# Blocks of V as the stationary operand in a recurrence, with its gates as columns and its data kept on the chip

### What does this kernel compute?

```python
x = x + gcn(layernorm(x))            # four graph convolutions
xi, xg, xo = (layernorm(x) @ U + b for the gates i, c, o)
def step(carry, xs):                  # 3125 times
    h, c = carry
    i_t = sigmoid(xi_t + h @ V_i)
    g_t = tanh(xg_t + h @ V_c)
    o_t = sigmoid(xo_t + h @ V_o)
    c_new = h * c + i_t * g_t
    h_new = o_t * tanh(c_new)
    return (h_new, c_new), h_new
x = x + hs
x = x + gat(layernorm(x))            # graph attention
x = x + moe(layernorm(x))            # 8 experts, 2 chosen
```

### What does the change do?

In a step, 32x32 column blocks of V (128 rows, 32 columns) are the stationary operand and one column of H is the moving one, so each gate lands in PSUM as a column, and both transposes go. The state is handled in two halves, a and b: each has its scan, its tanh and its H, and the products with half a may start before half b is there. ScalarE reads PSUM, in the order LO (half a of i and c), HI (half b), OG (gate o). The input part is computed transposed by a new phase into SBUF (`preT`) and put into PSUM for two steps at a time by a product with the identity (`seed`); the fillers are 14. The states stay in SBUF (`hist`), where the add phase takes them.

```diff
-STEPS = 4
+STEPS = 2
...
+PLACE = ((0, 0), (1, 0), (0, 1), (1, 1), (2, 0), (2, 1))
+def cell_phase(nc, io, dr, preT):
...
+                for r, (n, j) in enumerate(parts):
+                    pe.wait_ge(emptied, i * R + r + 1)
+                    for k in range(2):
+                        last = nc.tensor.matmul(prod[:, j, 0:HALF], U[:, k, j, :], xT[:, k, n * HALF:(n + 1) * HALF],
+                                                start=(k == 0), stop=(k == 1))
+                    last.then_inc(prod_ready, 1)
...
+            def finish(i):
+                for r, (n, j) in enumerate(parts):
+                    dve.wait_ge(prod_ready, i * R + r + 2)
+                    nc.vector.tensor_scalar(preT[:, j, bass.ds(i * BL + n * HALF, HALF)], prod[:, j, 0:HALF], bcol[:, j:j + 1],
+                                            None, ALU.add).then_inc(emptied, 1)
+            normalize(0, True)
+            with dve.Fori(0, GROUPS - 1) as i:
+                normalize(i + 1, False)
+                finish(i)
+            finish(GROUPS - 1)
...
+def scan_phase(nc, io, dr, preT, hist):
...
         @block.scalar
         def _(act):
             with act.Fori(0, LOOPS) as i:
                 for b in range(SLOTS):
                     t = i * SLOTS + b + 1
-                    act.wait_ge(gt_ready, t)
-                    nc.scalar.activation(AB[:, :, 0:5:4], GT[:, :].rearrange("p (a b) -> p a b", a=2)[:, :, 0:64:32], ACT.Tanh)\
-                        .then_inc(ig_ready, 1)
-                    act.wait_ge(ot_ready, t)
-                    nc.scalar.activation(O[:, :], OT[:, 0:64:32], ACT.Tanh)
-                    act.wait_ge(c_ready, t)
-                    nc.scalar.activation(Tc[:, :], C[:, 1:6:4], ACT.Tanh).then_inc(tc_ready, 1)
+                    now = slice(b % STEPS, 2 * STEPS, STEPS)
+                    act.wait_ge(lo_ready, t)
+                    nc.scalar.activation(AB[:, 0, :, 0], LO[:, b // STEPS, now], ACT.Tanh).then_inc(iga_ready, 1)
+                    act.wait_ge(hi_ready, t)
+                    nc.scalar.activation(AB[:, 1, :, 0], HI[:, b // STEPS, now], ACT.Tanh).then_inc(igb_ready, 1)
+                    act.wait_ge(o_ready, t)
+                    nc.scalar.activation(O[:, :], OG[:, b // STEPS, now], ACT.Tanh)
+                    act.wait_ge(ca_ready, t)
+                    nc.scalar.activation(Tc[:, 0:1], C[:, 0, 1:2], ACT.Tanh).then_inc(ta_ready, 1)
+                    act.wait_ge(cb_ready, t)
+                    nc.scalar.activation(Tc[:, 1:2], C[:, 1, 1:2], ACT.Tanh).then_inc(tb_ready, 1)
...
             with dve.Fori(0, LOOPS) as i:
                 for b in range(SLOTS):
                     t = i * SLOTS + b + 1
-                    dve.wait_ge(gi_ready, t)
-                    nc.vector.transpose(GT[:, :], GI[:, b % 2, 0:128]).then_inc(gt_ready, 1)
-                    dve.wait_ge(o_ready, t)
-                    nc.vector.transpose(OT[:, :], OG[:, b % 2, 0:64]).then_inc(ot_ready, 1)
-                    dve.wait_ge(ig_ready, t)
-                    nc.vector.tensor_tensor_scan(C[:, :], A, B, 1.0, ALU.add, ALU.mult).then_inc(c_ready, 1)
+                    dve.wait_ge(w_ready, t)
+                    dve.wait_ge(iga_ready, t)
+                    nc.vector.tensor_tensor_scan(C[:, 0, :], AB[:, 0, 0, :], AB[:, 0, 1, :], 1.0, ALU.add, ALU.mult)\
+                        .then_inc(ca_ready, 1)
+                    dve.wait_ge(igb_ready, t)
+                    nc.vector.tensor_tensor_scan(C[:, 1, :], AB[:, 1, 0, :], AB[:, 1, 1, :], 1.0, ALU.add, ALU.mult)\
+                        .then_inc(cb_ready, 1)
+                    dve.wait_ge(ta_ready, t)
+                    nc.vector.scalar_tensor_tensor(H[:, b, 0:1], O[:, 0:1], 1.0, Tc[:, 0:1], ALU.add, ALU.mult).then_inc(ha_ready, 1)
+                    dve.wait_ge(tb_ready, t)
+                    nc.vector.scalar_tensor_tensor(H[:, b, 1:2], O[:, 1:2], 1.0, Tc[:, 1:2], ALU.add, ALU.mult).then_inc(hb_ready, 1)
+                    dve.wait_ge(ha_ready, t + 1)
+                    dve.wait_ge(hb_ready, t + 1)
+                    nc.vector.tensor_tensor(AB[:, :, 0, 1], H[:, b, :], C[:, :, 1], ALU.mult).then_inc(w_ready, 1)
                     if b % STEPS == 0:
-                        dve.wait_ge(H_free[b // STEPS], i + 1)
-                    dve.wait_ge(tc_ready, t)
-                    nc.vector.scalar_tensor_tensor(H[:, b, :], O[:, :], 1.0, Tc[:, :], ALU.add, ALU.mult).then_inc(h_ready, 1)
-                    dve.wait_ge(h_ready, t + 1)
-                    nc.vector.tensor_tensor(A[:, 1:6:4], H[:, b, :], C[:, 1:6:4], ALU.mult).then_inc(w_ready, 1)
+                        nc.vector.tensor_copy(stage[:, 1 - b // STEPS, :, :], preT[:, :, bass.ds(i * SLOTS + b + STEPS, STEPS)])\
+                            .then_inc(staged, 1)
+                nc.vector.tensor_copy(hist[:, bass.ds(i * SLOTS, SLOTS), :], H[:, :, :])
         @block.tensor
         def _(pe):
-            pe.wait_ge(cleared, 2)
+            pe.wait_ge(made, 2)
+            pe.wait_ge(cleared, 1)
             pe.wait_ge(V_ready, 2)
+            def seed(side):
+                for bank, j in banks:
+                    for q in range(4):
+                        nc.tensor.matmul(bank[32 * q:32 * q + 32, side, 0:2 * STEPS], ident[:, 32 * q:32 * q + 32],
+                                         stage[:, side, j:j + 2, :], start=True, stop=False, tile_position=(0, 32 * q),
+                                         skip_group_check=True)
+            def add(bank, j, b, k):
+                for g in range(2):
+                    col = g * STEPS + b % STEPS
+                    gate, half = PLACE[j + g]
+                    for q in range(4):
+                        c = q * 192 + gate * 64 + half * 32
+                        last = nc.tensor.matmul(bank[32 * q:32 * q + 32, b // STEPS, col:col + 1],
+                                                V[:, k, c:c + 32], H[:, (b - 1) % SLOTS, k:k + 1],
+                                                start=False, stop=(k == 1), tile_position=(0, 32 * q), skip_group_check=True)
+                return last
             for _ in range(20):
                 nc.tensor.matmul(junk[:, :], warm[:, 0:P], warm[:, :], start=True, stop=True)
+            pe.wait_ge(staged, 1)
+            seed(0)
             with pe.Fori(0, LOOPS) as i:
                 for b in range(SLOTS):
-                    if b % STEPS == 0:
-                        pe.wait_ge(stage_in[b // STEPS], i * 16 + 16)
-                    parts = ((GI, 0, 128, gi_ready), (OG, 128, 64, o_ready))
-                    for dst, c, w, _s in parts:
-                        for q in range(4):
-                            c0 = (b % STEPS) * 768 + q * G + c
-                            last = nc.tensor.matmul(dst[32 * q:32 * q + 32, b % 2, 0:w], first[:, :],
-                                                    stage[:, b // STEPS, c0:c0 + w], start=True, stop=False,
-                                                    tile_position=(0, 32 * q))
+                    t = i * SLOTS + b + 1
+                    pe.wait_ge(ha_ready, t)
+                    add(LO, 0, b, 0)
+                    add(HI, 2, b, 0)
+                    pe.wait_ge(hb_ready, t)
+                    add(LO, 0, b, 1).then_inc(lo_ready, 1)
+                    add(HI, 2, b, 1).then_inc(hi_ready, 1)
+                    add(OG, 4, b, 0)
+                    add(OG, 4, b, 1).then_inc(o_ready, 1)
                     if b % STEPS == STEPS - 1:
-                        last.then_inc(stage_used, 1)
+                        pe.wait_ge(staged, i * 2 + b // STEPS + 2)
+                        seed(1 - b // STEPS)
                     for _ in range(FILL):
                         nc.tensor.matmul(junk[0:32, 0:FW], warm[:, 0:32], warm[:, 0:FW], start=True, stop=True)
-                    pe.wait_ge(h_ready, i * SLOTS + b + 1)
-                    h = H[:, (b - 1) % SLOTS, :]
-                    for dst, c, w, ready in parts:
-                        for k in range(2):
-                            for q in range(4):
-                                last = nc.tensor.matmul(dst[32 * q:32 * q + 32, b % 2, 0:w],
-                                                        h[:, k:k + 1].to_broadcast([P, 32]),
-                                                        V[:, k, q * G + c:q * G + c + w], start=False, stop=(k == 1),
-                                                        tile_position=(0, 32 * q))
-                        last.then_inc(ready, 1)
...
-def add_phase(nc, io, dr):
+def add_phase(nc, io, dr, hist):
...
-            pe.sem_inc(h_used, RING)
             pe.wait_ge(made, 2)
-            with pe.Fori(0, GROUPS) as i:
-                for u in range(RING):
-                    t = i * RING + u
-                    pe.wait_ge(res_ready, t + 1)
-                    pe.wait_ge(h_in[u], i * 16 + 16)
-                    for k in range(2):
```

(248 more changed lines are left out.)

7 lines of the change are left out of this document (2 added, 5 removed).

### What does the profiler show before the change?

How to read it: one execution, slowest core, us unless ns; L and a number is a source line. 1 busy time by engine, 2 the same in 40 slices (tenths; PEclk the granted TensorE clock), 3 DMA queues, 4 the chain that set the end, 5 groups by cost and what they waited for, 6 DMA issues and landing times. The chain is left out here.

```text
span 10032.3 us, 477972 instructions
## 1 busy us (share of the span) xinstructions
PE 7241.0 (72%) x206726; PEld 5832.7 (58%) x206726; DVE 4742.3 (47%) x18327; ACT 2703.5 (27%) x11093; POOL 1882.0 (19%) x1158
## 2 busy tenths in 40 slices
PE   3343289878888888888888888888888882156578
PEld 1000044467777777777777777777777771033356
DVE  4444200244444444444444444444444445699722
ACT  2232101022222222222222222222222222244312
POOL 2666600016664000000000000000000001155400
PEclk7555599899999999999999999999999995577779
DMA  5111177551111000000000000000000005522210
GB/s 189 5 5 4 3 277 260 188 196 2 2 2 2 2 2 2 2 2 2 2 2 2 2 2 2 2 2 2 2 2 2 2 2 186 122 89 87 70 59 24
DMA packets 369587, 455.10 MB, mean 45 GB/s; under 512 B 270598, under 2 KB 317790, under 8 KB 345522
## 3 DMA queue, kind: packets, MB, share of 16 engines
q1 hardware_dynamic: 227600, 321.53, 10.7%
q0 software_dynamic: 128768, 84.96, 5.5%
q10 hardware_dynamic: 13184, 48.21, 1.2%
HBM read 333.86 MB, written 120.68 MB: 45 GB/s over the span
## 5 line engine op out<-in xcount | busy, mean ns | idle before, releaser
L982 PE MATMUL sc_GI<-sc_V,sc_H 128*32 128x128 f32 x50048 | 2013.8, 279 | 1023.8 <-DVE sc_H L947 1022.0
L982 PEld LDWEIGHTS sc_GI<-sc_V,sc_H 128*32 128x32 f32 x50048 | 1175.2, 109 | 1401.6 <-DVE sc_H L947 1399.7
L975 PE MATMUL sc_junk<-sc_warm 128*32 128x64 bf16 x50048 | 1970.0, 193 | 0.0
L936 DVE STREAM_TRANSPOSE sc_GT<-sc_GI 128x128 f32<-128x128 f32 x3128 | 991.4, 317 | 1790.9 <-PE sc_GI L982 1786.6
L905 ACT ACTIVATE sc_AB<-sc_GT 128x4 f32<-128x4 f32 x3128 | 656.0, 210 | 4193.7 <-DVE sc_GT L936 4193.7
L975 PEld LDWEIGHTS sc_junk<-sc_warm 128*32 128x32 bf16 x50048 | 1755.7, 98 | 0.0
L982 PE MATMUL sc_OG<-sc_V,sc_H 128*32 128x64 f32 x50048 | 1271.7, 219 | 1.8 <-issue 1.8
L968 PE MATMUL sc_GI<-sc_stage,sc_first 128*32 128x128 f32 x25024 | 1265.9, 274 | 0.0
L982 PEld LDWEIGHTS sc_OG<-sc_V,sc_H 128*32 128x32 f32 x50048 | 1099.7, 110 | 1.9 <-issue 1.9
L323 POOL MEMSET ad_ident<- 128x128 f32 x1 | 0.2, 204 | 5105.2 <-POOLq L81 5105.2
L947 DVE SCALAR_TENSOR_TENSOR sc_H<-sc_O,sc_Tc 128x2 f32<-128x2 f32 x3128 | 504.2, 161 | 899.4 <-ACT sc_Tc L911 897.7
(11 more groups left out here) (215 smaller groups left out, 6507.0 us busy)
## 6 DMA issues: line engine op xcount, KB each, us to landing
gc_cnt<-s_count SPq DMA_DIRECT2D x100, 1600.0 KB, 6.8
s_count<-n_zeros ACTq DMA_DIRECT2D x25, 1600.0 KB, 37.6
s_countT<-sc_zeros POOLq DMA_DIRECT2D x25, 1600.0 KB
mx_cnt<-s_count SPq DMA_DIRECT2D x25, 1600.0 KB, 6.8
ga_ct<-s_countT SPq DMA_DIRECT2D x125, 320.0 KB, 3.0
ga_wh<-s_wh SPq DMA_DIRECT2D x125, 128.0 KB, 2.8
sc_stage<-s_pre SPq DMA_DIRECT2D x782, 12.0 KB
s_hT<-sc_H SPq DMA_DIRECT2D x782, 4.0 KB
```

The lines of the kernel that those rows point to most:

```text
L936: nc.vector.transpose(GT[:, :], GI[:, b % 2, 0:128]).then_inc(gt_ready, 1)
L975: nc.tensor.matmul(junk[0:32, 0:FW], warm[:, 0:32], warm[:, 0:FW], start=True, stop=True)
L982: last = nc.tensor.matmul(dst[32 * q:32 * q + 32, b % 2, 0:w], h[:, k:k + 1].to_broadcast([P, 32]), V[:, k, q * G + c:q * G + c + w], star ...
```

### How long did it take before?

| what | value |
|---|---|
| time, median of two runs | 10035.97 us |
| profiled execution: its own time, its span | 10033.87 us, 10032.3 us |
| TensorE matmuls busy | 7241.0 us (72%) |
| TensorE weight loads busy | 5832.7 us (58%) |
| VectorE busy | 4742.3 us (47%) |
| ScalarE busy | 2703.5 us (27%) |
| GpSimd busy | 1882.0 us (19%) |

### Did it help?

New time over old: 1.0624, so slower.

| | before | after |
|---|---|---|
| time, median of two runs | 10035.97 us | 10662.24 us (10661.04 to 10663.43) |
| ratio, 95% interval | | 1.0624 [1.0578, 1.067] |
| profiled execution: its own time, its span | 10033.87, 10032.3 us | 10663.43, 10661.9 us |
| first to last update of H, 3128 steps | 2080.0 to 8272.7: 1.98 us a step | 2061.3 to 8913.2: 2.19 us a step |
| granted clock, 4000 to 8000 us | 1.00 | 0.50 |

The kernel is 6% slower, not 9% faster. First the timeline of a step of the kernel after, beside the earlier trace rows; the columns are the same.

A forecast was written before the change was run, and what follows sets the result against it. The recurrence was taken as the bound: 3128 steps of 1.96 us, 6131 of 10036 us. A 1.69 us step saves 845 us, plus 60 us outside the loop, giving 9130 us, 8 times in 10 between 8750 and 10350.

The forecast's parts named there:

- The transpose leaves the ring: In each step, engines wait on each other from H to next H; the 0.32 us transpose and its hand-off go.
- one-column pairs are cheap: TensorE's gate products: 96 pairs of load and multiply a step for 32, taken at 8 ns each.
- a smaller risk: TensorE's clock: single columns keep the array less busy, with 14 fillers for 16; no size or chance of its own.
- The strongest way to the other side: TensorE's pairs can't beat 12.7 to 14 ns: step about 2.14 us, kernel some 10,550 us; no chance of its own.
- Staging, seeds and copies in idle time: In the step loop: staging, seeds and copies to the history fall into idle time, adding nothing.
- 60 us outside the loop: Add and input stages: 60 us saved in all, including the add stage no longer waiting 26 us for h.

### Why the prediction failed

**The main cause.** The kernel is slower because TensorE ran the steps at half the clock: 0.50 from 4000 to 8000 us, where the kernel before had 1.00. The steps cost 6852 us where they cost 6193 before (first to last update of H), 659 us more; the stages just before and behind them gave some 36 us back, and the kernel lost 626. At the full clock the changed steps do gain. With a burst of fillers put ahead of every 136 steps, the steps behind a burst ran at 1.00 and took 1.60 us, against 1.96 before; then the clock fell, with TensorE busy, and they took 2.17 on average again (10784.03 us in all). And one run of the changed steps, with 20 matmuls like the old gate matmuls as fillers, took 2.19 us a step for 1000 us at 1.00 and 3.57 us at 0.50, with GpSimd at work beside them or not: the clock alone is worth 1.38 us a step in the same code.

**The transpose leaves the ring, and one-column pairs are cheap: right.** A pair of load and multiply was put at 8 ns, a guess, since no row of before had such a pair. At the full clock the 96 pairs of the first step, from 2059.90 us to the first filler at 2060.72, took 0.82 us, 8.5 ns each. The step was put at 1.69 us and measured 1.60, and in part that is luck, for two terms were off in opposite directions. ScalarE was to have the output gate some 1.07 us after H, and got it after 1.15 (H ends at 2061.45, the gate's activation starts at 2062.60). From there to the next H some 0.46 us were counted, two activations one behind the other, and it took 0.29, as the second started 0.06 us behind the first.

**The clock as "a smaller risk": the step that failed.** The sum carried the 1.00 of the kernel before over to a stream of other matmuls and put no price on losing it; at 0.50 the step that it had at 1.69 us took 2.03 to 2.32. It had looked at the clock that the old stream was granted, not at which part of it earned the clock. The fillers did not: without them the kernel before took 10057.54 us, against 10062.58 with them on the same chip, and kept 1.00 at 61% busy. What remained there are the gate and input matmuls of 128 and 64 columns, and they are what the change takes away. The single-column pairs, seeds and fillers in their place had TensorE busy for 4000 of 4000 us at 0.50.

The Trainium skill, "TensorE: Matmul & The Clock Gate", section "What's actually happening", says that the throttled clock is the default and activity releases it, with two states of 1.2 and 2.4 GHz. The trace shows the two states, 0.50 and 1.00, and adds that a TensorE that is busy all the time by the profile may still be at the lower one.

**The strongest way to the other side: right in size, wrong in cause.** It was put as a pair that can't go faster than 12.7 to 14 ns, with 10,550 us. (The 10,550 goes with a step of 2.14 us, which is the sum for 12.7 ns; for 14 ns the same sum gives 2.26 us, and some 10,920.) The pairs took 13.5 ns and the kernel 10662. But that is the half clock, not a floor of the pair: 8.5 ns at 1.00.

**Staging, seeds and copies in idle time: right by themselves, but the fillers behind them don't fit at this clock.** At 0.50 the fillers take some 0.9 us a step, and every second step starts late behind the seeds and them: 2.32 us against 2.03. With the 14 fillers left out all steps took 2.03 to 2.04 us and the changed kernel 10245.25, 417 less, at the same 0.50. They were there for the clock and only cost.

**60 us outside the loop: about 36.** The first update of H comes 18.7 us earlier (where it falls differs by up to 13 us between runs of the same code), and from the last one to the last addition there are 25.7 us instead of 43.5. This was no part of the miss.

**What stays open.** Which property of the stream brings the clock wasn't settled: 40 fillers a step of 128 columns in bfloat16 brought nothing that lasted, 16 like the old gate matmuls some 10 us at 1.00, and 20 of these some 1080 us, until a pause. The two kinds differ in more than their number and columns: the bfloat16 ones multiply zeros, the others float32 values of V. (Zeros alone don't keep the clock away: the burst of fillers ahead of every 136 steps multiplies zeros too and had 1.00.) Whether any filler fits into a step of 1.60 us and keeps the clock wasn't found. Had it held, the loop would be about 3128 x 1.60 = 5005 us, 1190 less than before: an estimate. What makes TensorE pause isn't shown either, but in the changed kernel the clock falls without one too: behind each of the 23 bursts it fell with no gap of more than 0.5 us in TensorE's work.

### What carries over to other kernels?

Before a sum takes the granted clock over from the old profile, ask which matmuls earned it: leave out the fillers, or whatever the change removes, and look at the clock again. Swapping the operands so that one column moves makes a multiply cheap, here 8.5 ns with its weight load at the full clock, yet it can cost the clock for everything TensorE does in that stage. Where the clock is at the lower level, fillers that don't raise it should go: here they cost 417 us.

### What did the runs show of the hardware?

The same stream can run at either clock for long. The changed steps with 20 fillers like the old gate matmuls had 1.00 from 2150 to 3150 us and 0.50 from 3200 to 12500, and between the two stretches lay only a few microseconds in which TensorE paused and, just before, the end of GpSimd's work. After an earlier pause the same steps had been at 0.50 until 2112 us and back at 1.00 by 2113, with TensorE busy; what made the difference isn't shown. The kernel before had a pause too, at 3174 to 3178 us, fell to 0.50 and was back at 1.00 by 3182.

At like clocks the changed step is the faster one at both levels: 1.60 us against 1.96 at 1.00. At 0.50 it takes 2.03 to 2.32 us. The kernel before, in the windows where its own clock was down (0.50 from 2093 to 2095 us, 0.62 in the microsecond after), had two updates of H 2.77 us apart, though part of that step ran above 0.50:

```profile
2093.97 0.16 DVE L947 SCALAR_TENSOR_TENSOR sc_H<-sc_O,sc_Tc 128x2 f32<-128x2 f32 x1 [0.28 <-ACT sc_Tc L911]
...
2096.74 0.16 DVE L947 SCALAR_TENSOR_TENSOR sc_H<-sc_O,sc_Tc 128x2 f32<-128x2 f32 x1 [0.27 <-ACT sc_Tc L911]
```

One-column pairs spread over four column groups follow each other every 8.5 ns at the full clock and every 13.5 ns at half of it. The Trainium skill, "TensorE: Matmul & The Clock Gate", section "Back-to-back issue gap", gives a floor of about 25 ns from matmul to matmul for 1 to 64 columns. Over the four groups together the trace is below that, at 8.5 ns, and there the measurement decides. For one group it need not contradict the floor: an estimate from the 8.5 ns is that four pairs go out in 34 ns, and which of them are on the same group the trace doesn't show.
